# Latent attention: four of sixteen maximum chunks moved between the value products, the partition sums behind a unit's own value products, the quotient ahead of the rounds

## The edit

Four of the next-but-one unit's 16 chunks (its first query group) are computed between the value products, two after key block 3 and two after block 8, each pair behind a wait for the keys or queries it reads. The other 12 follow the exponents of blocks 0 to 11, one each. `sum_spread` of a unit moves from ahead of the next unit's value products to behind its own. VectorE's order changes to match, and `quotient` stands ahead of the rounds' subtractions. The wait for the second last exponent moves from ahead of the first round to ahead of the second.

```diff
--- before.py
+++ after.py
@@ -385,7 +385,7 @@
         QB = BODY * 2
         R0 = 6
         CH = ((0, 400), (400, 800), (800, 1200), (1200, KPAD))
-        CHUNKS_AFTER = (2, 1, 1, 2, 1, 1, 2, 1, 1, 2, 1, 1, 0)
+        AHEAD = {3: (0, 1), 8: (2, 3)}
         LAST_ROUND = R0 + 2 * (QUADS - 3)
 
         BANKS0 = [psM, psV[0], psV[1], psE[0], psE[1], psE[2]]
@@ -488,7 +488,7 @@
             pe.matmul(o, KThi[bb][:, kt * P:kt * P + m], queries(qt, 0, 8), start=True, stop=False)
             pe.matmul(o, KTlo[bb][:, kt * P:kt * P + m], Qm[qt % 2][:, :], start=False, stop=True).then_inc(s_tp, 1)
 
-        def values(pe, u, qt):
+        def values(pe, u, qt, ahead):
 
             if not (isinstance(u, int) and u < 2):
                 pe.wait_ge(s_ctx, 2 * u - 2)
@@ -500,6 +500,13 @@
                 for k in range(2):
                     last = pe.matmul(psV[qt % 2][64 * k:64 * k + 64, 0:QP], KV[qt // 2 % 4][0:n, kt, :],
                                      weights_of(qt, kt)[:, k * QP:(k + 1) * QP], start=(kt == 0), stop=(kt == KT - 1))
+                if ahead and kt in AHEAD:
+                    if ahead == "K":
+                        pe.wait_ge(s_mhi, rounds_before(u) + (1 if kt == 3 else 2))
+                    else:
+                        pe.wait_ge(s_mlo, rounds_before(u) + (1 if kt == 3 else 2) if ahead == "Q" else LAST_ROUND)
+                    for c in AHEAD[kt]:
+                        scores(pe, u + 2, (qt + 2) % QB, 0, c)
             last.then_inc(s_pv, 1)
 
         def sum_spread(pe, u, qt):
@@ -566,6 +573,8 @@
                         scores(pe, 0, 0, k, c)
                 pe.wait_ge(s_mlo, R0)
                 shift_rows(pe, 0)
+                for c in range(4):
+                    scores(pe, 1, 1, 0, c)
 
                 def step(i, qt, last):
 
@@ -573,28 +582,27 @@
                     u = i * QB + qt
                     nxt = (qt + 1) % QB
                     more = not (last and qt == QB - 1)
-                    first = isinstance(u, int) and u == 0
-                    chunk = 0
+                    ahead = None if last and qt >= QB - 2 else rounds_of(qt, last)[0][0] if rounds_of(qt, last) else "none"
                     for kt in range(KT):
                         exponents(pe, u, qt, kt)
                         if kt == 0 and more:
                             pe.wait_ge(s_mlo, rounds_before(u))
-                        for _ in range(CHUNKS_AFTER[kt] if more else 0):
-                            scores(pe, u + 1, nxt, chunk // 4, chunk % 4)
-                            chunk += 1
-                    pe.wait_ge(s_ex, KT * u + KT - 1)
+                        if more and kt < 12:
+                            scores(pe, u + 1, nxt, kt // 4 + 1, kt % 4)
                     for n, (kind, slot, g) in enumerate(rounds_of(qt, last)):
                         bank = (psM, psE[2])[n]
+                        if n == 1:
+                            pe.wait_ge(s_ex, KT * u + KT - 1)
                         if kind == "K":
                             pe.wait_ge(s_rope, (i * BODY + qt // 2 + 2) * 3)
                             k_round(pe, slot, g, bank)
                         else:
                             q_round(pe, i * 2 + qt // 4 + 1, g, bank)
                     if more:
+                        pe.wait_ge(s_ex, KT * u + KT - 2)
                         shift_rows(pe, u + 1)
-                    if not first:
-                        sum_spread(pe, u - 1, qt - 1)
-                    values(pe, u, qt)
+                    values(pe, u, qt, ahead)
+                    sum_spread(pe, u, qt)
 
 
                 for qt in range(QB):
@@ -604,7 +612,6 @@
                         step(i, qt, False)
                 for qt in range(QB):
                     step(TURNS - 1, qt, True)
-                sum_spread(pe, QUADS - 1, QB - 1)
 
             @block.scalar
             def _(act):
@@ -699,12 +706,15 @@
                                                          view(slice(64 * half, 64 * half + 64)).bitcast(F32), ALU.subtract)
                         last.then_inc(s_mlo, 1)
 
-                def maxima(u):
-                    for k in range(4):
-                        for c, (a, b) in enumerate(CH):
-                            dve.wait_ge(s_sc, 16 * u + 4 * k + c + 1)
-                            dve.tensor_reduce(nm[:, k, c:c + 1], psS[c % 2][:, 0:min(b, KEYS) - a], AX.X,
-                                              ALU.max).then_inc(s_mx, 1)
+                def maxima(u, c0, c1):
+                    for n in range(c0, c1):
+                        k, c = n // 4, n % 4
+                        a, b = CH[c]
+                        dve.wait_ge(s_sc, 16 * u + n + 1)
+                        dve.tensor_reduce(nm[:, k, c:c + 1], psS[c % 2][:, 0:min(b, KEYS) - a], AX.X,
+                                          ALU.max).then_inc(s_mx, 1)
+                    if c1 < 16:
+                        return
                     dve.wait_ge(s_mx, 16 * u + 16)
                     if not (isinstance(u, int) and u == 0):
                         dve.wait_ge(s_mT, u)
@@ -727,22 +737,28 @@
                     misc(g, "K", 0, g, BANKS0[g])
                 for g in range(2):
                     misc(2 + g, "Q", 0, g, BANKS0[2 + g])
-                maxima(0)
+                maxima(0, 0, 16)
                 for g in range(2, 4):
                     misc(2 + g, "Q", 0, g, BANKS0[2 + g])
+                maxima(1, 0, 4)
 
                 def turn(i, last):
                     for qt in range(QB):
                         u = i * QB + qt
                         if not (last and qt == QB - 1):
-                            maxima(u + 1)
+                            maxima(u + 1, 4, 16)
+                        if not (isinstance(u, int) and u == 0):
+                            quotient(u - 1, qt - 1, i * BODY + (qt - 1) // 2)
                         todo = rounds_of(qt, last)
+                        ahead = not (last and qt >= QB - 2)
                         if todo:
                             misc(R0 + 2 * u, *todo[0], psM)
-                        if not (isinstance(u, int) and u == 0):
-                            quotient(u - 1, qt - 1, i * BODY + (qt - 1) // 2)
+                        if ahead:
+                            maxima(u + 2, 0, 2)
                         if todo:
                             misc(R0 + 2 * u + 1, *todo[1], psE[2])
+                        if ahead:
+                            maxima(u + 2, 2, 4)
                 turn(0, False)
                 with dve.Fori(1, TURNS - 1) as i:
                     turn(i, False)
```

## The program it belongs to

```python
q_r = jnp.einsum('bshq,hqr->bhsr', q_big, W_qr)
k_r = jnp.einsum('bld,hdr->bhlr', kv_rope, W_kr)
scores = jnp.einsum('bhsr,bhlr->bhsl', q_r, k_r)
attn = jax.nn.softmax(scores, axis=-1)
ctx_c = jnp.einsum('bhsl,bld->bhsd', attn, kv_rope)
```

## Where the time went without the edit

| | |
|---|---|
| time, median of 3 runs | 1582.81 us (1582.51 to 1584.35) |
| profiled execution, its time | 1585.09 us |
| its span in the trace | 1583.0 us |
| TensorE busy | 1370.4 us (87%) |
| VectorE busy | 927.8 us (59%) |
| ScalarE busy | 685.6 us (43%) |
| GpSimd busy | 898.0 us (57%) |
| VectorE maximum of a chunk (L706), x512 | mean 572 ns |
| ScalarE exponent of a block (L644), x384 | mean 600 ns |
| GpSimd additions of 128x1536 (L537), x64 | mean 3458 ns |

### One profiled run, no edit

One profiled execution on the slowest core, in us unless ns is written; L12 is line 12 of the kernel. 1 busy time (PEld: TensorE's weight loads), 2 busy tenths in 40 slices (PEclk: granted clock), 3 DMA queues, 4 the chain that ended last, 5 costly groups with the idle time before them and its releaser, 6 DMA issues. The chain is left out here.

```text
span 1583.0 us, 21313 instructions
## 1 busy us (share of the span) xinstructions
PE 1370.4 (87%) x7256; PEld 986.1 (62%) x7256; DVE 927.8 (59%) x1684; ACT 685.6 (43%) x1308; POOL 898.0 (57%) x622
## 2 busy tenths in 40 slices
PE   6699999998999999987658999976735369999998
PEld 6466666666666666663336888852422248888886
DVE  4767677775777777416974333346779953333333
ACT  0466666665666666502214333323414033333332
POOL 2198888887888887725313555526304115555553
PEclk9699999999999999998879999988977569999999
DMA  8000000000000000000003334310000024334432
GB/s 255 11 11 11 11 11 12 12 11 13 12 12 11 11 12 1 1 1 27 0 17 89 114 116 116 106 37 0 1 27 0 1 62 116 106 104 116 116 108 62
DMA packets 48990, 73.67 MB, mean 47 GB/s; under 512 B 29628, under 2 KB 31932, under 8 KB 48480
## 3 DMA queue, kind: packets, MB, share of 16 engines
q1 hardware_dynamic: 48896, 72.47, 16.3%
HBM read 71.07 MB, written 1.38 MB: 46 GB/s over the span
## 5 line engine op out<-in xcount | busy, mean ns | idle before, releaser
L706 DVE TENSOR_REDUCE la_nm<-la_psS 128x1 f32<-128x400 f32 (+1 forms) x512 | 281.8, 572 | 78.8 <-PE la_psS L465 55.8
L644 ACT ACTIVATE la_PT<-la_psE 128x512 f32<-128x512 f32 x384 | 228.7, 600 | 203.9 <-PE la_psE L489 185.7
L1247 POOL TENSOR_TENSOR f_hlo<-f_h,f_hhi 128x512 fp32r<-128x512 f32 x116 | 149.9, 1292 | 249.8 <-ACT f_hhi L1395 249.8
L1451 DVE TENSOR_TENSOR f_t<-f_psU,f_cw 128x512 f32<-128x512 f32 x116 | 80.2, 691 | 300.3 <-PE f_psU L1279 300.2
L537 POOL TENSOR_TENSOR la_PS<-la_PS,la_PT 128x1536 f32<-128x1536 f32 x64 | 221.3, 3458 | 7.1
L465 PE MATMUL la_psS<-la_KThi,la_Q 128*128 128x400 f32 (+1 forms) x512 | 190.2, 385 | 9.9 <-DVE la_Q L698 5.8
L1395 ACT ACTIVATE f_hhi<-f_h 128x512 fp32r<-128x512 f32 x116 | 73.3, 632 | 272.6 <-DVE f_h L1456 272.6
L488 PE MATMUL la_psE<-la_Q,la_KThi 128*128 128x512 f32 (+1 forms) x416 | 169.2, 407 | 5.0 <-issue 4.3
L501 PE MATMUL la_psV<-la_PT,KV 128*64 128x256 f32 x1536 | 171.2, 379 | 0.0
L533 POOL TENSOR_TENSOR la_PS<-la_PT 128x1536 f32<-128x1536 f32 x32 | 111.9, 3498 | 104.2 <-ACT la_PT L644 87.8
L489 PE MATMUL la_psE<-la_Qm,la_KTlo 128*128 128x512 f32 (+1 forms) x416 | 165.7, 398 | 0.0
(11 more groups left out here) (307 smaller groups left out, 2608.2 us busy)
## 6 DMA issues: line engine op xcount, KB each, us to landing
f_cw<-f_combine SPq DMA_DIRECT2D x88, 256.0 KB, 3.9
f_Wraw<-in_f_stream SPq DMA_DIRECT2D x58, 384.0 KB, 4.5
raw<-in_ctx SPq DMA_DIRECT2D x16, 384.0 KB
lw_wq<-in_wq SPq DMA_DIRECT2D x1, 2048.0 KB, 17.0
lw_wo<-in_woT SPq DMA_DIRECT2D x1, 2048.0 KB, 22.1
f_cw<-f_combine SPq DMA_DIRECT2D x4, 448.0 KB, 3.8
lw_wkcq<-in_wkcqT SPq DMA_DIRECT2D x1, 1536.0 KB, 13.1
f_cw<-f_combine SPq DMA_DIRECT2D x4, 384.0 KB, 4.0
```

The lines of the kernel that those rows point to most:

```text
L644: act.activation(weights_of(qt, kt), psE[kt % 3][0:rows(kt), :], ACT.Exp).then_inc(s_ex, 1)
L706: dve.tensor_reduce(nm[:, k, c:c + 1], psS[c % 2][:, 0:min(b, KEYS) - a], AX.X, ALU.max).then_inc(s_mx, 1)
L1247: pool.tensor_tensor(hlo[blk][:, :], h[blk][:, :], hhi[blk][:, :].bitcast(F32), ALU.subtract).then_inc(s_hlo, 1)
```

## On the chip

The edit cost 0.55% of the run time.

The changed kernel takes 1591.97 us (1590.84 to 1594.15, four runs) against 1582.66 us: 1.0055 times as long, with a 95% interval of 1.004 to 1.007. It is slower by about 9 us.

A forecast was written before the change was run, and what follows sets the result against it. A loop through GpSimd's additions, 18.98 us a unit, was to bound the attention stage: 4.6 us gained, 3.5 us lost in the last gaps, other effects about cancelling, net 1 to 2 us gained: 1581 us (1573 to 1591).

The forecast's parts named there:

- The ring: Latent attention stage: additions 13.27 us, handovers about 0.1, sums 0.91, next unit's first six exponents 4.7; 18.98 us a unit.
- strongest other way: First six exponents of a unit don't come sooner: loop 19.97 us, kernel about 1612 us; with half that loss, 1597 us.
- the baseline: Latent attention stage before: mean of 19.14 us a unit from unit 0 to 29, against 18.98 us; 4.6 us gained.
- The last units: The two last gaps, in units without rounds, go from 17.25 to about 18.98 us: 3.5 us lost.
- TensorE's own saving: Exponent loop, 12 maximum chunks instead of 16: 1.4 us less per unit; four chunks between value products give back 0.8 us.

## Review

### Why the prediction was wrong

The forecast was 1581 us (1573 to 1591 us), a gain of 1 to 2 us; measured were 1591.97 us, a loss of 9 us.

The main cause of the outcome: the partition sums behind a unit's own value products close a ring, GpSimd's additions, sums, the next unit's first six exponents, GpSimd's additions again, that takes 19.0 to 19.2 us a unit whatever TensorE saves outside it. With the chunks moved and the sums left one unit late, the kernel takes 1566.9 us, 17 us below the 1584.0 us that the kernel before took beside it; with the sums in their new place as well it takes 1592.0 us, 25 us more. With the sums' place as the only change it takes 1626.6 us. With the whole change but GpSimd's last two additions left out, which opens the ring from its other side, it takes 1565.0 us.

**The ring was foreseen, and inside the hardware loop its size was right.** The prediction summed it to 18.98 us; the timeline has 19.00 us. Additions were put at 13.27 us and measured 13.26 us, the way to the sixth exponent at 4.7 us and measured 4.66 us. In the units outside the loop the ring takes about 0.2 us more, 19.2 us, with additions of 13.41 us. The prediction's strongest other way, a ring of 19.97 us if the first six exponents came no sooner, is what the kernel with the sums' place as its only change has, 19.95 us in most units of the loop. The 1612 us named for that way are less than the 1626.6 us it took: outside the loop a unit takes 20.1 us, and eight of the 31 steps lose a further 1.3 us at a lower granted clock.

TensorE can't go round the wait. The Trainium skill, in "TensorE: Matmul & The Clock Gate", section "Step-by-step: what each phase is for", says that matmuls stay in program order and only weight loads are pulled ahead. The trace agrees: the next unit's first matmul starts at 321.94 us, 1.02 us behind the sums that waited until 320.92 us, though it needs nothing from them.

**The step that failed is the baseline.** The prediction held the ring of 18.98 us against a mean of 19.14 us a unit before and booked 29 times 0.16 us, 4.6 us, as gained. That mean had a single gap of 25.93 us in it, between the first additions of units 15 and 16, where the loop begins its second pass and TensorE stands idle for about 2 us twice. From the timeline of the kernel before:

```profile
361.35 3.49 POOL L533 TENSOR_TENSOR la_PS<-la_PT 128x1536 f32<-128x1536 f32 x1 [0.44 <-ACT la_PT L644]
...
377.31 0.50 PE L488 MATMUL la_psE<-la_Q,la_KThi 128*128 128x512 f32 x1 [2.03 <-issue]
...
380.72 0.79 PE L488 MATMUL la_psE<-la_Q,la_KThi 128*128 128x512 f32 x1 [2.31 <-issue]
...
387.28 3.49 POOL L533 TENSOR_TENSOR la_PS<-la_PT 128x1536 f32<-128x1536 f32 x1 [9.96 <-ACT la_PT L644]
```

The gap is still there after the change (24.70 us) and is no rate. Without it a unit took (555.25 - 25.93) / 28 = 18.90 us before, so even a ring of 18.98 us is no gain: over the 28 steps it loses 2.2 us, 28 times 0.08 us, where 4.6 us were booked as gained. The ring's size was a second, smaller miss: with 19.2 us outside the loop a unit after takes 19.10 us in the mean, another 3.2 us, so that the 28 steps lose 5.4 us. The shorter single gap gives back 1.2 us.

**The same mean hid where the loss is.** In the loop's second pass the ring equals the old pace, 152.12 us for eight units against 152.15 us. In the first eight units the ring takes 19.2 us each and the old order 18.8 us: 3.1 us lost. In the last seven steps, where the last three units have no rounds and so less work on TensorE, 6.3 us are lost, 4.4 us of them in the last two.

**The last units** were forecast to lose 3.5 us in two gaps, and lost 4.4 us: the direction was right, and the ring measured 19.12 and 19.80 us there instead of 18.98 us. In the last of the two TensorE waited 2.75 us for GpSimd, the granted clock was 0.91, and the way to the sixth exponent took 676.27 - 670.92 = 5.35 us instead of 4.66 us, though no chunks stand between these exponents; the kernel after has this line:

```profile
669.90 1.09 PE L517 MATMUL la_psV<-la_PS,la_ones 128*64 128x256 f32 x8 [2.75 <-POOL la_PS L549]
```

The three together, 5.4 - 1.2 + 4.4 = 8.6 us, are the stage's 598.32 - 589.73 = 8.59 us.

**TensorE's own saving was mis-sized in both terms.** From the first exponent to the first round the exponent loop went from 10.50 us (299.13 to 309.63) to 8.32 us (302.93 to 311.25), 2.2 us where 1.4 us were estimated. The kernel before has these lines:

```profile
299.13 0.50 PE L488 MATMUL la_psE<-la_Q,la_KThi 128*128 128x512 f32 x1
...
309.63 0.65 PE L422 MATMUL la_psM<-ident,KV 128*128 128x128 f32 x4
```

The value products with four chunks among them take 7.7 us in a unit with key rounds (304.31 to 312.01 us with GpSimd's last two additions left out, where the sums don't wait), 0.5 us of it a wait for the new keys, against 5.72 us before: 2.0 us given back where 0.8 us were estimated. Neither decided the outcome, since the ring set the pace. What is left over for TensorE showed only when the ring was opened: 149.14 us for the eight units of the loop's second pass with the sums one unit late, against 152.15 us before.

So the ring carried the argument, and a gain of 4.6 us in one term and a loss of 3.5 us in another were left to decide the sign. The gain was an average's artefact.

### What to carry to other kernels

Work that is handed over one unit late is slack: taking the delay out ties two engines' times into one sum, so add up the ring before moving a consumer next to its producer. Where TensorE issues in order, a wait at the end of a unit delays the start of the next one, and with it the very engine that is waited for. Take a unit's pace from a stretch of plain units, with single gaps left out, before it is compared with a new limit that is only a per cent away.

### What the runs showed of the hardware

- Behind a short wait of TensorE the granted clock can fall, and need not. In the kernel whose only change was the sums' place, two waits of 1.28 us look the same. After the one that ended at 297.69 us the granted clock stayed at 1.00, the higher of its two levels (2.4 GHz). In the unit with the one that ended at 461.96 us it was 0.92, that is in part the lower level (1.2 GHz): the exponents' matmuls took 0.6 us instead of 0.4 us for about 3 us, and the unit took 1.3 us more. What decides between the two is not shown. In the plain units after the change, where TensorE's waits for GpSimd were at most 0.8 us between 150 and 600 us, the granted clock was 1.00.
- A chunk of scores costs TensorE twice as much among the value products as among the exponents. With the chunks moved, in two pairs, and the sums one unit late, in a unit whose products wait for nothing, products and four chunks take 294.55 - 287.39 = 7.16 us against 5.72 us without chunks, 0.36 us a chunk. The same chunk between two exponent blocks takes 0.18 us of TensorE, from 307.37 to 307.55 us in the kernel after. The prediction had put the four among the products at 0.8 us, 0.2 us each.
- GpSimd's addition of 128x1536 in float32 takes 3.42 to 3.53 us in all five kernels. The Trainium skill, "GPSIMD Engine Reference", section "3.1 Elementwise — side-by-side cycle accounting", gives 4497 ns for an addition of 2048 columns, by which I estimate 3.37 us here; the trace agrees within 5%.
